# Cross-attention scores turned so that the context lies on the partitions, the softmax taken over two groups of four chunks

### What is the reference?

```python
x = x + xattn(layernorm(x), ctx, Wq, bq, Wk, bk, Wv, bv)
# xattn: q = x @ Wq + bq; k = ctx @ Wk + bk; v = ctx @ Wv + bv
#        sim = q @ k.T * 256 ** -0.5         (256 tokens x 4096 rows)
#        out = softmax(sim, axis=-1) @ v
x = x + self_attention(layernorm(x))
x = x + ffn(layernorm(x))
```

### Which lines change?

The scores are computed with the context rows on the partitions and all 256 tokens along the free axis, so the probabilities come out as the weighted sums want them, and the 64 transposes go. A token's maximum then lies across partitions. The chunks form two groups of four; for a group, VectorE takes the running maximum of its chunks elementwise, folds it, TensorE turns it, VectorE reduces it and puts the shifts on a diagonal, and TensorE spreads them over all partitions with a matrix of ones. VectorE subtracts the shift from each step's scores in SBUF, ScalarE takes the exponentials in place, and the weighted sums of a group stay in one PSUM bank per tile, so the running sum is gathered twice per tile rather than eight times. The scale of the scores moves into g. ScalarE copies the scores from PSUM to SBUF. Of the low parts, GpSimd makes those of two turned chunks (5, 6) and five chunks of rows (1, 4, 7, 6, 5); before it was four and five. The low parts of the probabilities are subtracted from SBUF on VectorE, where before they were subtracted from PSUM. Half of the experts' weights are loaded after the first group's sums, half after all sums.

The core of the diff (from some functions only the new lines are shown; the hand-written orders of the engines are left out, but for what follows from them: TensorE computes the scores of chunks 0 to 6 before the first weighted sum):

```diff
-    LAG = 2
-    STEPS = ([(k, 0) for k in range(LAG)] + [(k - LAG * t, t) for k in range(LAG, NC) for t in range(TT)]
-             + [(k, 1) for k in range(NC - LAG, NC)])
+    GROUPS = ((0, 1, 2, 3), (4, 5, 6, 7))
+    NG = len(GROUPS)
+    GROUP_OF = [g for g, chunks in enumerate(GROUPS) for _ in chunks]
+    STEPS = [(k, t) for chunks in GROUPS for t in range(TT) for k in chunks]
     NS = len(STEPS)
-    FADES = [sum(1 for k, _ in STEPS[:n + 1] if k) for n in range(NS)]
     STEP_OF = {step: n for n, step in enumerate(STEPS)}
+    MAXED = [sum(1 for j in range(k + 1) if j not in (chunks[0] for chunks in GROUPS)) for k in range(NC)]
+    MAX_FIRST = (3, 7)
...
+            def load_early_w1(e):
+                if e == 0:
+                    for k in range(NC - RAW_RING, NC):
+                        wait_turned_low(sp, k)
+                elif e == 1:
+                    sp.wait_ge(s_done, NC)
+                elif e == 2:
+                    for k in (NC - 2, NC - 1):
+                        wait_rows_low(sp, k)
                 else:
+                    wait_rows_low(sp, NC - 3)
+                    sp.wait_ge(pv_done, STEP_OF[GROUPS[0][-1], TT - 1] + 1)
+                load_w1(e)
+            def load_early_w2(e):
+                sp.wait_ge(pv_done, STEP_OF[GROUPS[0][-1], TT - 1] + 1)
+                load_w2(e)
+            def load_late_w1(e):
+                sp.wait_ge(pv_done, NS)
+                load_w1(e)
+            def load_late_w2(e):
+                sp.wait_ge(pv_done, NS)
+                load_w2(e)
...
+            def scores_high(k):
+                if k >= 2:
+                    pe.wait_ge(sc_ready, k - 1)
+                    pe.wait_ge(max_ready, MAXED[k - 2])
                 if k == 0:
                     pe.wait_ge(ld_turned[0], 16)
+                    for b in range(JB // 2):
+                        whole_scores(b)
+                    return
+                pe.wait_ge(tH_ready, k)
+                for b in range(JB):
                     for c in range(DC):
+                        pe.wait_ge(gH_ready, c + 1)
+                        mm(S_bank[k % 2][:, b], tH[:, k % T_RING, c, b * P:(b + 1) * P], gH[:, c], start=(b % 2 == 0 and c == 0),
+                           stop=False, skip_group_check=True)
+                    for c in range(DC):
+                        pe.wait_ge(gL_ready, c + 1)
+                        mm(S_bank[k % 2][:, b], tH[:, k % T_RING, c, b * P:(b + 1) * P], gL[:, c], start=False,
+                           stop=False, skip_group_check=True)
+            def whole_scores(b):
+                for c in range(DC):
+                    pe.wait_ge(g32_ready, c + 1)
+                    last = mm(S_bank[0][:, b], t0[:, c, b * P:(b + 1) * P], g32[:, c], start=(c == 0), stop=(c == DC - 1))
+                return last
+            def scores_low(k):
+                if k == 0:
+                    for b in range(JB // 2, JB):
+                        last = whole_scores(b)
                     last.then_inc(s_done, 1)
                     return
+                wait_turned_low(pe, k)
+                for b in range(JB):
+                    for c in range(DC):
+                        last = mm(S_bank[k % 2][:, b], tL[:, k % T_RING, c, b * P:(b + 1) * P], gH[:, c], start=False,
+                                  stop=(c == DC - 1), skip_group_check=True)
                 last.then_inc(s_done, 1)
+            def turn_max(g):
+                pe.wait_ge(row_max_ready, g + 1)
+                pe.wait_ge(rstd_row_ready, 1)
+                if g:
+                    pe.wait_ge(shift_ready, g)
+                for t in range(TT):
+                    last = transpose(turn_bank[:, t * P:(t + 1) * P], row_max[:, t * P:(t + 1) * P])
+                last.then_inc(turned_max, 1)
+            def spread_max(g):
+                pe.wait_ge(diagonal_ready, g + 1)
+                pe.wait_ge(rstd_all_ready, 1)
+                if g:
+                    pe.wait_ge(shift_all_ready, g)
+                mm(spread_bank[:, 0:TOK], ones_sq[:], diagonal[:], start=True, stop=True).then_inc(spread_done, 1)
             def weigh(n, part):
                 k, t = STEPS[n]
+                first = k == GROUPS[GROUP_OF[k]][0]
+                final = k == GROUPS[GROUP_OF[k]][-1]
+                if part == 0 and first:
+                    pe.wait_ge(attnw_scaled, 1)
+                    pe.wait_ge(qbk_ready, 1)
+                    if GROUP_OF[k]:
+                        pe.wait_ge(acc_ready, (GROUP_OF[k] - 1) * TT + t + 1)
                 if k == 0:
                     pe.wait_ge(ld_ctx[0], 16)
+                    pe.wait_ge(ones_col_ready, 1)
+                    pe.wait_ge(p_ready, n + 1)
                     for b in ((0, 1, 2), (), (3,))[part]:
+                        last = mm(A_bank[t][:, 0:D + 2], sc_of(0)[:, b, t * P:(t + 1) * P], c0[:, b],
+                                  start=(b == 0), stop=False, skip_group_check=True)
                     if part == 2:
                         last.then_inc(pv_done, 1)
                     return
                 if part == 0:
+                    wait_high(pe, n)
                     pe.wait_ge(cH_ready, k)
+                    pe.wait_ge(ones_col_ready, 2)
                 if part == 1:
+                    wait_rows_low(pe, k)
                 if part == 2:
+                    wait_low(pe, n)
+                left, right, width = ((pH, high_c(k), D + 2), (pH, low_c(k), D), (pL, high_c(k), D + 2))[part]
                 for b in range(JB):
+                    last = mm(A_bank[t][:, 0:width], left[:, n % P_RING, b], right[:, b],
+                              start=(first and part == 0 and b == 0), stop=(final and part == 2 and b == JB - 1),
+                              skip_group_check=True)
                 if part == 2:
                     last.then_inc(pv_done, 1)
...
+            def keep_scores(k):
+                act.wait_ge(s_done, k + 1)
+                act.wait_ge(qbk_done, 1)
+                if k in MAX_FIRST:
+                    act.wait_ge(max_ready, MAXED[k])
+                A(sc_of(k), S_bank[k % 2], ACT.Copy).then_inc(sc_ready, 1)
+            def keep_shift(g):
+                act.wait_ge(spread_done, g + 1)
+                if g:
+                    for n in range(NS):
+                        if GROUP_OF[STEPS[n][0]] < g:
+                            wait_less(act, n)
+                A(shift_all[:], spread_bank[:, 0:TOK], ACT.Copy).then_inc(shift_all_ready, 1)
             def exps(n):
+                wait_less(act, n)
+                A(sc_own(n), sc_own(n), ACT.Exp).then_inc(p_ready, 1)
+            def fades(g):
+                act.wait_ge(shift_ready, g + 1)
+                A(fade[:], fall[:], ACT.Exp).then_inc(fade_ready, 1)
             def high_p(n):
+                act.wait_ge(p_ready, n + 1)
                 if n >= P_RING:
                     act.wait_ge(pv_done, n - P_RING + 1)
+                A(pH[:, n % P_RING], sc_own(n), ACT.Copy).then_inc(high_act, 1)
...
+            def max_scores(k):
+                dve.wait_ge(s_done, k + 1)
+                if k not in MAX_FIRST:
+                    dve.wait_ge(sc_ready, k + 1)
+                first = GROUPS[GROUP_OF[k]][0]
+                if k == first + 1:
+                    dve.wait_ge(sc_ready, first + 1)
+                    if GROUP_OF[k]:
+                        dve.wait_ge(row_max_ready, GROUP_OF[k])
                 else:
+                    dve.wait_ge(max_ready, MAXED[k - 1])
+                before = sc_of(first) if k == first + 1 else block_max[:]
+                V.tensor_tensor(block_max[:], S_bank[k % 2], before, ALU.max).then_inc(max_ready, 1)
+            def fold_max(g):
+                dve.wait_ge(max_ready, MAXED[GROUPS[g][-1]])
+                if g:
+                    dve.wait_ge(turned_max, g)
+                V.tensor_reduce(row_max[:], block_max[:].rearrange("p b i -> p i b"), AX.X, ALU.max).then_inc(row_max_ready, 1)
+            def column_max(g):
+                dve.wait_ge(turned_max, g + 1)
+                dve.wait_ge(qbk_ready, 1)
+                chain(V.tensor_reduce(own_max[:], turn_bank[:, 0:TOK].rearrange("p (t j) -> p t j", t=TT), AX.X, ALU.max))
+                chain(V.tensor_tensor(top[:, g], own_max[:], qbk_sb[:], ALU.add))
+                if g:
+                    chain(V.tensor_tensor(top[:, g], top[:, g], top[:, g - 1], ALU.max))
+                    chain(V.tensor_tensor(fall[:], top[:, g - 1], top[:, g], ALU.subtract))
+                V.tensor_tensor(shift[:, g], top[:, g], qbk_sb[:], ALU.subtract).then_inc(shift_ready, 1)
+            def diagonals(g):
+                dve.wait_ge(shift_ready, g + 1)
+                if g:
+                    dve.wait_ge(spread_done, g)
+                for t in range(TT):
+                    ins = V.tensor_scalar(diagonal[:, t * P:(t + 1) * P], ident[:], shift[:, g, t:t + 1], None, ALU.mult)
+                ins.then_inc(diagonal_ready, 1)
```

(238 more changed lines are left out.)

596 lines of the change are left out of this document (201 added, 395 removed).

### What does the profiler show before the change?

How to read it: one execution, slowest core, us unless ns; L and a number is a source line. 1 busy time by engine, 2 the same in 40 slices (tenths; PEclk the granted TensorE clock), 3 DMA queues, 4 the chain that set the end, 5 groups by cost and what they waited for, 6 DMA issues and landing times.

```text
span 120.4 us, 2381 instructions
## 1 busy us (share of the span) xinstructions
PE 113.2 (94%) x880; PEld 83.7 (69%) x880; DVE 82.1 (68%) x205; ACT 55.7 (46%) x106; POOL 29.2 (24%) x34
## 2 busy tenths in 40 slices
PE   5998969998999999999999999999989999999990
PEld 2356638677888989898898998777766345526550
DVE  1714799999999999998875954794895543033041
ACT  4015989855275587764542543546538101103011
POOL 6520699988000330240000013013002110000000
PEclk9999999999999999999999999999999999999999
DMA  3999998920799999999999999999932220000002
GB/s 65 405 389 388 415 386 313 390 80 8 261 381 405 416 422 430 415 390 252 211 231 234 239 260 407 411 420 407 366 124 105 102 89 19 0 0 5 0 0 87
DMA packets 8686, 29.90 MB, mean 248 GB/s; under 512 B 866, under 2 KB 2532, under 8 KB 7652
## 3 DMA queue, kind: packets, MB, share of 16 engines
q1 hardware_dynamic: 8388, 29.24, 67.8%
q10 hardware_dynamic: 288, 0.53, 1.1%
HBM read 29.50 MB, written 0.26 MB: 247 GB/s over the span
## 4 chain that ended last, share of the span: by engine, by line
PE 76%; DVE 13%; DMA 5%; issue 2%; ACT 1%; POOL 1%; SPq 0%; DVEq 0%; ACTq 0%
PE psum L594 16%; PE psum L478 11%; PE psum L756 6%; PE psum L777 6%; DMA wv_sb<-in_weights 5%; PE psum L546 4%; PE psum L556 4%; PE psum L549 4%; PE psum L482 3%; PE psum L632 3%; DVE wv_sb L1329 3%; PE psum L798 2%; PE psum L654 2%; PE psum L491 2%; PE psum L622 2%
## 5 line engine op out<-in xcount | busy, mean ns | idle before, releaser
L594 PE MATMUL psum<-c_hl,pH 128*128 128x258 f32 (+1 forms) x112 | 17.9, 293 | 0.5 <-ACT pH L1031 0.5
L594 PEld LDWEIGHTS psum<-c_hl,pH 128*128 128x128 f32 x112 | 15.3, 189 | 1.4 <-issue 0.7
L428 POOL TENSOR_TENSOR c_hl<-raw_ctx,c_hl 128x1024 fp32r<-128x1024 f32 x5 | 11.0, 2201 | 18.5 <-ACT c_hl L990 18.5
L1017 ACT ACTIVATE p_sb<-psum,shift,score_scale 128x512 f32<-128x512 f32 x16 | 12.4, 777 | 4.9 <-DVE shift L1279 1.9
L438 POOL TENSOR_TENSOR root<-base,neg_half 128x1 f32<-128x1 f32 (+1 forms) x8 | 4.6, 583 | 39.5 <-DVE base L1359 21.4
L1031 ACT ACTIVATE pH<-psum 128x512 fp32r<-128x512 f32 x14 | 8.3, 595 | 9.7 <-PE psum L478 8.2
L1277 DVE TENSOR_REDUCE chunk_max<-psum 128x1 f32<-128x512 f32 x16 | 11.0, 685 | 1.5 <-PE psum L556 1.3
L433 POOL TENSOR_TENSOR t_hl<-raw_turned,t_hl 128x1024 fp32r<-128x1024 f32 x4 | 9.6, 2390 | 6.8 <-ACT t_hl L983 6.8
L1295 DVE TENSOR_TENSOR pL<-psum,pH 128x512 fp32r<-128x512 f32 x14 | 9.6, 685 | 1.7 <-ACT pH L1031 1.6
L478 PE MATMUL psum<-ident,p_sb 128*128 128x128 f32 x64 | 9.7, 274 | 0.9 <-ACT p_sb L1017 0.7
L546 PE MATMUL psum<-t_hl,gH 128*128 128x512 f32 x28 | 10.0, 440 | 0.0
(11 more groups left out here) (174 smaller groups left out, 226.4 us busy)
## 6 DMA issues: line engine op xcount, KB each, us to landing
over_t<-in_L_ffn_w SPq DMA_DIRECT2D x5, 1024.0 KB, 14.9
over_c<-in_L_ffn_w SPq DMA_DIRECT2D x5, 1024.0 KB, 14.0
w_early<-in_L_ffn_w SPq DMA_DIRECT2D x4, 1024.0 KB, 11.3
raw_turned<-in_ctx_turned SPq DMA_DIRECT2D x7, 512.0 KB, 6.1
raw_ctx<-in_ctx_rows SPq DMA_DIRECT2D x7, 512.0 KB, 8.0
over_raw<-in_L_ffn_w SPq DMA_DIRECT2D x1, 1024.0 KB, 14.0
b_sb<-in_L_ffn_b SPq DMA_DIRECT2D x2, 512.0 KB
over_p<-in_L_ffn_w SPq DMA_DIRECT2D x1, 1024.0 KB, 21.7
```

The costliest lines, as they stand in the source:

```text
L428: nc.gpsimd.tensor_tensor(cL[:, k % C_RING], raw[:, k % RAW_RING], cH[:, k % C_RING, :, 0:D].bitcast(F32), ALU.subtract).then_inc(cL_ready ...
L594: last = mm(A_bank[n % 2][:, 0:width], left[:, n % P_RING, b * P:(b + 1) * P], right[:, k % C_RING, b], start=(part == 0 and b == 0), stop ...
L1017: A(p_sb[:, n % P_RING], S_bank[n % 2], ACT.Exp, bias=shift[:, t, k % SHIFTS:k % SHIFTS + 1], scale=score_scale[:, t:t + 1]).then_inc(p_re ...
```

### What were the times without the change?

| | us |
|---|---|
| median of three runs | 123.51 |
| the profiled execution | 122.26 |
| its span in the trace | 120.4 |
| TensorE matmuls busy | 113.2 (94%) |
| TensorE weight loads busy (beside the matmuls) | 83.7 (69%) |
| VectorE busy | 82.1 (68%) |
| ScalarE busy | 55.7 (46%) |
| GpSimd busy | 29.2 (24%) |

### What did the forecast say?

TensorE was taken to bound the kernel from 28.08 to 73.94 us; 7.0 us saved, less 1.5 for new TensorE work, less 2 for GpSimd waits, gave 3.5 us off: 120.0 us, range 116.0 to 125.0.

### What happened to the run time?

New time over old: 1.0494, so slower.

The changed kernel takes 131.16 us (median of four runs, 129.37 to 132.91) against 123.41 us before (123.10 to 124.76 in the same comparison): the ratio is 1.0494, with a 95% interval of 1.0351 to 1.0638. The profiled execution took 132.11 us with a span of 130.4 us.

What follows compares the result with a forecast made beforehand.

Steps and rivals of the forecast that it cites:

- turns of the probabilities: On TensorE between 28.08 and 73.94 us: removing these 16 turns of 0.44 us each saves about 7.0 us.
- new small products: Added on TensorE: the turned maxima, the spread shifts and the spread scale, an estimated 1.5 us.
- waits of VectorE for GpSimd: VectorE's new SBUF-to-SBUF work waits for GpSimd; two or three such waits hold up TensorE, an estimated 2 us lost.
- the slack of the loads: The later loads of half the experts' weights were said to have over 20 us of slack, so no loss was counted.
- slowed subtractions of 1,024 columns: On VectorE: a subtraction takes 3.13 us beside a GpSimd subtraction of 2.21 us, ending just after it, and 1.23 us alone.
- The rival named in the forecast: VectorE sets the pace; five of seven GpSimd subtractions hold TensorE 1.9 us each: about 127.5 us; slower by over 2%, 0.19.

### Why was the prediction wrong?

**What was forecast.** 120.0 us, 3.5 us faster: turns of the probabilities worth 7.0 us off TensorE, 1.5 us of new small products on it, 2 us lost to waits of VectorE for GpSimd; and the later loads of half the experts' weights were given "over 20 us of slack". Measured: 131.16 us, ratio 1.0494 (1.0351 to 1.0638).

**The step that failed is the slack of the loads.** The main cause of the loss is the load of b1 (the experts' first bias, four rows of 4 KB each repeated over 32 partitions) running together with the late weights (half of the experts' weights, eight loads of 1 MB). The change lets the late weights start only after the last weighted sum, at 73.44 us, and b1 only after the first group's, at 62.64 us behind 5 MB of other weights. So b1 and the late weights share the queue, and from 76 to 94 us all loads together move 228 GB/s, where 413 were moved with b1's bytes fetched as plain rows. What follows is behind: TensorE waits 1.03 us for w1 and 6.69 us for b2 (the second bias, last in the queue), which lands at 117.19 us, and 64 matmuls after that wait take 5.04 us at a granted clock of 0.72. With b1's plain rows (so other bias values) and nothing else changed, the kernel took 122.22 us, a ratio of 0.978 (0.9716 to 0.9845) to the kernel before; there TensorE waits for no load and the same 64 matmuls take 3.66 us. With every value right, the late weights held until b1 had landed, 12.1 us later, b2 behind them landed 6.3 us earlier and the ratio was 1.0036 (0.9973 to 1.0099).

The forecast gave its figure for the slack without working it out from a rate. The trace of the kernel before already showed a slow stretch: where b1 is loaded there (53 to 71 us) the DMA engines are busy all the time and move only 245 GB/s, and the last loads of its page trickle at about 100 GB/s on a few of them:

```profile
53.00:71.00 18.00, 18.00 (x128) 16.69 (x127) 14.45 (x36) 8.80 (x19) 0.56 (x1) 1.00 1.01 245
```

(The columns are us, busy time of matmuls, weight loads, VectorE, ScalarE and GpSimd with the number of their instructions, granted clock, DMA share, GB/s.) Before, TensorE waited for none of those loads, since the queue had worked ahead since 31 us. The change spent that lead, and the slow stretch came to the end of the kernel. It is not the late start alone: the kernel before, with its own late weights held until its last weighted sum, took 123.42 us, a ratio of 1.003 (0.9979 to 1.0081); there b1 was issued at 59.60 us and its tail ran alone until the late weights started.

That tail moved 104 GB/s at a DMA share of 0.25: it used about a quarter of the engines. The Trainium skill, "DMA: Bandwidth & Descriptors", section "Rules for kernel authors", says that an outermost dimension of size c below 16, such as a leading broadcast, confines a transfer to at most c engines; b1's outermost dimension is 4, and the share agrees with that. In the changed kernel 113 GB/s at a share of 0.28 are left between 104 and 112 us, which fits that b1's engines, kept by it until the rate rises at about 94 us, still held their part of the late weights. Why all engines run at half their rate while b1 is loaded beside other weights is not settled: the plain rows took away both the small outermost dimension and the repeated reading of the same four rows, and no run separates the two.

**The turns went as forecast, but what replaced them cost more, and the rest did not arrive.** The 64 transposes went. What came instead was 3.8 us, not 1.5: the two turned maxima took 0.45 us each, the two spreads 1.22 and 0.70, and the turn and spread of the scale 0.53 and 0.43. Between 14 and 74 us TensorE's matmuls were busy for 58.30 us before and for 55.31 us after, 3.0 us less (the first two lines are before, the next two after):

```profile
14.00:34.00 20.00, 18.30 (x96) 13.72 (x95) 19.27 (x32) 13.98 (x22) 15.15 (x7) 1.00 0.68 254
34.00:74.00 40.00, 40.00 (x272) 36.63 (x272) 33.31 (x79) 22.94 (x44) 6.07 (x5) 1.00 1.00 333
...
14.00:34.00 20.00, 17.35 (x129) 16.53 (x129) 18.15 (x28) 14.99 (x16) 9.43 (x4) 0.98 0.86 312
34.00:74.00 40.00, 37.96 (x278) 36.45 (x278) 35.22 (x65) 24.64 (x43) 7.79 (x6) 0.97 0.61 229
```

But the last weighted sum ended only 0.5 us earlier than before, not 3.5; the rest is time in which TensorE now idles.

**The waits for GpSimd were right in kind, and met other instructions.** The forecast counted on slowed subtractions of 1,024 columns. (It read one of them as ending just after GpSimd's; by its rows it ended 1.08 us after, at 30.79 against 29.71 us.) The waits fell on the round of the maximum: an addition on two columns took 1.71 us at 31.19 us, until GpSimd's 2.18 us from 30.70 us were over, and a step on Wproj's means took 2.27 us at 51.09 us. TensorE idled for 2.02 and 1.95 us before the two spreads, and after the first its granted clock was 0.56 of full speed from 33.67 to 37.20 us, a mix of its levels of 2.4 and 1.2 GHz:

```profile
33.67 1.22 PE L660 MATMUL psum<-diagonal,ones_sq 128*128 128x256 f32 x2 [2.02 <-DVE diagonal L1388]
...
55.18 0.70 PE L660 MATMUL psum<-diagonal,ones_sq 128*128 128x256 f32 x2 [1.95 <-DVE diagonal L1388]
...
33.67:37.20 3.53, 3.53 (x16) 3.35 (x17) 2.26 (x5) 1.81 (x3) 0.00 (x0) 0.56 0.64 225
```

The Trainium skill, "SBUF — State Buffer", section "Who interferes with whom", says that a VectorE instruction with two SBUF inputs contends with a GpSimd instruction that reads SBUF, and that the port pair they share is an exclusive lock; the trace agrees, 31.19 + 1.71 being 32.90 us and GpSimd's end 30.70 + 2.18 being 32.88 us. With b1's plain rows, moving GpSimd out of both rounds brought the end of the weighted sums forward by 1.2 us and left the ratio as it was (0.9778 against 0.978), while the medians fell from 122.22 to 120.6 us; the five subtractions that then stood beside GpSimd took 6.00 us instead of 3.10.

**The rival named in the forecast was the wrong one.** It put a slower kernel at 127.5 us through GpSimd's waits. With the eight late loads left out, so that no load is waited for in the second group of experts, the kernel took 122.68 us, a ratio of 0.9958 (0.9919 to 0.9996): the computation alone would not have been slower. A forecast that had priced the late loads by the 245 GB/s of the old trace would have had them end at 73.4 us + 8.4 MB / 245 GB/s, an estimated 108 us, before b2 and the trickle, and so on the path: with b1's plain rows the matmuls that waited for them begin at 103.19 us.

### What carries over to other kernels?

When a change lets loads start later, price them by the rate that the trace shows in the stretch that they will share with the worst of the other loads, and look at what stands ahead of them in the same queue; a mean rate hides both. A load that keeps only a quarter of the DMA engines busy is best finished before anything that somebody waits for begins: here even waiting 12 us for it was faster. And transposes taken off TensorE are worth only what the steps that replace them leave: 3.8 us of new small products and two round trips through VectorE, with 2 us of idle time at each, used up nearly all of the 7 us of saved work.

### What did the runs show of the hardware that was not expected?

A broadcast load on a quarter of the DMA engines slowed all the others: 104 to 111 GB/s alone at a share of 0.25 to 0.29, 228 GB/s at a share of 1.02 together with the weights, 413 GB/s for the weights with plain rows. Nearly every packet took about twice as long while the two ran together (76 to 94 us): a median of 587 ns for 8 KB and 302 ns for 4 KB (245 packets; b1 has 256) in the changed kernel, 309 and 159 ns with plain rows; alone, with the late weights held, 4 KB packets took 159 ns (74 to 84 us). So b1's own engines were slowed too, and the reason stays open. Folding the maximum of 1,024 columns with a stride took 2.05 us, where an elementwise maximum of 1,024 columns took 1.22 us; GpSimd was at work beside every one of these folds, and no run separated its part from that of the stride or of the reduction.
